# The bias of the last batch as one more product in the PSUM sum

## The chip, the cores and the metric

One core of a Trainium2 chip runs the whole program in one launch. The metric is the device time of the execution in microseconds, taken as the median of several runs. A profile of one execution is given beside it; its times are counted from the start of the profiled span.

## What is computed

There are 16 batches of 512 tokens with 512 channels, in fp32. Two layers are added to the input, one after the other.

```python
# first layer: a weight of rank 30 for each batch
U = (mu @ W_dec + b_dec).reshape(B, IN_DIM + 1, K)
param = einsum('bik,kj->bij', U, V)
x = x + einsum('bsd,bde->bse', x, param[:, :-1]) + param[:, -1][:, None]
# second layer: one 512x512 weight, scaled per batch on both sides
styles = w @ (affine_w * gain).T + affine_b
d = rsqrt(sum((weight * styles) ** 2, axis=2) + 1e-08)
y = einsum('blc,oc->blo', x * styles[:, None], weight)
x = x + clip(y * d[:, None] + bias, -256, 256)
```

## The kernel before

**Tiling.** A batch is four tiles of 128 tokens by 512 channels. TensorE makes the large product of the second layer for a tile in twelve products of 128 rows by 512 columns (`main_tile`): for each of four channel blocks, the high part of x times the high part of the weight, the high part times the low part, and the low part times the high part. All twelve are summed in one PSUM bank. Batches 0 and 1 are treated apart in a first stage, while the decoder weights still arrive. From batch 2 on each engine walks the same loop over batches, `run_steps`, with one `step(b)` for each batch; the order inside a step is written out by hand for every engine, and semaphores tie the engines together.

**One step.** In step b TensorE runs tile 0 of batch b, transposes the input of batch b+1 into `xt_ps` (`transpose_x`, line 808), runs tile 1 with the small product `product_h(b+1)` (line 827) inside it, then tile 2, then the rank products of batch b+1, then tile 3. ScalarE copies the transposed input out of PSUM (`keep_xt`, line 355), and `product_h` reads those copies, one quarter of its 32 products for each of the four copies. VectorE adds the rank products to the input (`make_x1`, line 504), multiplies a tile's sum by d (`scale_y`, line 520) and clips it (line 526). GpSimd adds the bias (line 701) and adds the clipped tile to x1 (line 708). SyncE issues the transfers: the load of the input two batches ahead (line 282), the row of d spread over all partitions (line 285), and the store of a finished batch (line 290).

**The last batch.** In step 15 there is no next batch. GpSimd only finishes tile 3 of batch 14, and VectorE does the whole ending of each tile itself (`end_tile`, lines 626 to 630): add the bias, clip, add to x1. The fourth tile is cut in two halves of 256 columns, in two PSUM banks, so that VectorE can end the first half (line 670 and `end_tile`) while TensorE still makes the second (lines 1026 to 1028).

**SyncE ahead of the loop.** SyncE's queue is in order. Ahead of step 2 it issues 24 small transfers that stack the rank data of batches 0 and 1 (line 268), then the row of d for batch 3 (line 275). Then step 2 begins with the load of batch 4 (line 282), whose transposes TensorE runs in step 3.

Of the kernel before, what the change touches and what calls it, by code (L numbers as in the profile page):

```python
# [20 lines left out]
fp32 = mybir.dt.float32  # L21
# [7 lines left out]
def build(nc, x, cond, w_dec, b_dec, v_mat, weight, bias, affine_w, affine_b, out):  # L29
# [20 lines left out]


    HALVES = (slice(0, C // 2), slice(C // 2, C))
    TILE_STEPS, HALF_STEPS = 3, 4
    EARLY = 2
    LATE_FIRST = 3
    VA_RANKS = (slice(0, RANKS), slice(RANKS, 4 * GR))
# [3 lines left out]
    with ctx:  # L60
        def sb(name, shape, dt=fp32):
            return ctx.enter_context(nc.sbuf_tensor(name, shape, dt))
# [4 lines left out]
        def sem(name):  # L67
            return ctx.enter_context(nc.semaphore(name))
# [24 lines left out]
        style_sq = sb("style_sq", [P, CT, BG])  # L93
        newton = sb("newton", [P, P])
        d_rows = sb("d_rows", [P, P])
        d_dram = nc.dram_tensor("d_dram", [B, C], fp32, kind="Internal").ap()
        d_all = [sb(f"d_all{n}", [P, C]) for n in range(2)]
        bias_all = sb("bias_all", [P, C])
# [14 lines left out]
        late_h = [part[:, :, :].rearrange("p c k -> p (c k)") for part in (vt_hi, vt_lo)]  # L113
        first_x = x1[0]

        slots = [buf[:, :, :, :].rearrange("p m t n -> p (m t n)")[:, 0:7 * C].rearrange("p (t c) -> p t c", t=7)
                 for buf in dec]
        late_y = [[slots[0][:, t, :] for t in range(NT)], [slots[2][:, t, :] for t in range(NT)]]
# [74 lines left out]
        late_clipped = sem("late_clipped")  # L193
        late_done = sem("late_done")
        late_stored = sem("late_stored")

        block = ctx.enter_context(nc.Block())

# [18 lines left out]
        def _(eng):  # L217
# [24 lines left out]
            eng.wait_ge(d_stored, 16 * 4)  # L242
            for b in range(EARLY):
                eng.dma_start(d_all[b][:, :], d_dram[b].partition_broadcast(P)).then_inc(d_loaded[b], 16)
            eng.dma_start(bias_all[:, :], bias.partition_broadcast(P)).then_inc(bias_loaded, 16)

            eng.wait_ge(setup_pe, 3 + CT)
# [25 lines left out]
            eng.wait_ge(second_y_scaled, 1)  # L273
            eng.wait_ge(setup_dve, 17)
            eng.dma_start(d_all[1][:, :], d_dram[3].partition_broadcast(P)).then_inc(d_loaded[1], 16)

            def step(b, last=False):
                half, n = b % 2, b - EARLY
# [39 lines left out]
        def _(eng):  # L318
# [32 lines left out]
            def keep_xt(b, tiles=range(CT)):  # L351
                for c in tiles:

                    eng.wait_ge(xt_done, CT * b + c + 1)
                    eng.activation(xt_at(b, c), xt_ps[:, c, :], ACT.Identity).then_inc(xt_kept, 1)  # L355
# [95 lines left out]
            def step(b, last=False):  # L451
                if last:
                    return
                keep_xt(b + 1)
                stack_h(b + 1)
                split_x1(b + 1)
# [5 lines left out]
        def _(eng):  # L462
# [34 lines left out]
            def make_x1(b, t):  # L497
                half, n = b % 2, b - EARLY
                if t == 0 and n >= 2:

                    eng.wait_ge(out_stored[half], 16 * (n // 2))

                eng.wait_ge(rank_done, NT * n + t + 1)
                eng.tensor_tensor(x1[half][:, t, :], rank_ps[t % 2][:, :], x_in[half][:, t, :], ALU.add)\  # L504
                    .then_inc(x1_made, 1)
# [39 lines left out]

            eng.wait_ge(setup_pe, 10)
            eng.tensor_copy(tab_all[:, :, U0:U0 + 1], h_ps[:, 0:B].unsqueeze(2)).then_inc(setup_dve, 1)

            group1 = slice(GR, 2 * GR)
            eng.wait_ge(setup_act, 13)  # L550
# [72 lines left out]

            def end_tile(half, t, cols, done):

                eng.tensor_tensor(y[:, t, cols], y[:, t, cols], bias_all[:, cols], ALU.add).then_inc(last_step, 1)
                eng.wait_ge(last_step, done + 1)
                eng.tensor_scalar(y[:, t, cols], y[:, t, cols], CLAMP, -CLAMP, ALU.min, ALU.max).then_inc(last_step, 1)
                eng.wait_ge(last_step, done + 2)
                eng.tensor_tensor(x1[half][:, t, cols], x1[half][:, t, cols], y[:, t, cols], ALU.add)\  # L630
                    .then_inc(last_step, 1)

# [5 lines left out]

            def step(b, last=False):
                make_x1(b, 2)  # L640
                scale_y(b, 0)
                make_x1(b, 3)
                if b > EARLY:
                    clip(b - 1, 3)
                if not last:
                    clip(b, 0)
                    late_add_y(b)
                    stack_h(b + 1)
                    scale_y(b, 1)
                    late_add_x(b)  # L650
                    clip(b, 1)
                    scale_y(b, 2)
                    split_x1(b + 1)
                    make_x1(b + 1, 0)
                    make_x1(b + 1, 1)
                    scale_y(b, 3)
                    clip(b, 2)
                    late_clip(b)
                    return

                end_whole_tile(b, 0)
                for t in range(1, NT - 1):
                    scale_y(b, t)
                    end_whole_tile(b, t)

                eng.wait_ge(out_ready, NT * (b - EARLY))
                for n, cols in enumerate(HALVES):

                    eng.wait_ge(last_y_done, n + 1)
                    eng.tensor_tensor(y[:, NT - 1, cols], last_ps[n][:, cols], d_all[b % 2][:, cols], ALU.mult)\  # L670
                        .then_inc(last_step, 1)

                    eng.wait_ge(last_step, TILE_STEPS * (NT - 1) + HALF_STEPS * n + 1)
                    end_tile(b % 2, NT - 1, cols, TILE_STEPS * (NT - 1) + HALF_STEPS * n + 1)
# [5 lines left out]
        def _(eng):  # L680
# [62 lines left out]
            for b, t in LATE:  # L743
                if (b, t) == LATE[-1]:
                    eng.wait_ge(second_y_scaled, 1)
                eng.tensor_tensor(late_y[b][t], late_y[b][t], bias_all[:, :], ALU.add).then_inc(late_biased, 1)
            run_steps(eng, step)


        @block.tensor  # L750
        def _(eng):
# [118 lines left out]
            def main_tile(b, t, between=None, bank=None):  # L870
                half, n = b % 2, NT * (b - EARLY) + t
                if n == 1:

                    eng.wait_ge(second_y_scaled, 1)
                if n >= 2:

                    eng.wait_ge(y_scaled, n - 1)
                toks = slice(t * P, (t + 1) * P)
                bank = bank or y_ps[t % 2][:, :]
                for c in range(CT):  # L880
                    if t == 0:

                        eng.wait_ge(xm_lo_done, CT * b + c + 1)
                    eng.matmul(bank, xm_hi[half][:, c, toks], w_hi[:, c, :], start=c == 0, stop=False)  # L884
                    eng.matmul(bank, xm_hi[half][:, c, toks], w_lo[:, c, :], start=False, stop=False)  # L885
                    last = eng.matmul(bank, xm_lo[half][:, c, toks], w_hi[:, c, :], start=False,  # L886
                                      stop=c == CT - 1)
                    if between and c < CT - 1:
                        between(c)
                last.then_inc(y_done, 1)  # L890
                if between:
                    between(CT - 1)
# [101 lines left out]
            def step(b, last=False):  # L994
                def in_tile_0(c):
                    if c >= 2:
                        rank_tile(b, c)

                def in_tile_1(c):
                    if c == 0:  # L1000
                        late_rank_y(b)
                    if c == 1 and not last:
                        product_h(b + 1)

                def in_tile_2(c):
                    if c == 1:
                        late_rank_x(b)

                main_tile(b, 0, in_tile_0)
                if not last:  # L1010
                    transpose_x(b + 1)
                main_tile(b, 1, in_tile_1)
                main_tile(b, 2, in_tile_2)
                if not last:
                    add_rank(b + 1)
                    rank_tile(b + 1, 0)
                    rank_tile(b + 1, 1)
                    main_tile(b, 3)
                    return

                eng.wait_ge(x1_made, NT * (b - EARLY) + NT - 1)
                eng.wait_ge(y_scaled, NT * (b - EARLY) + NT - 2)
                toks = slice((NT - 1) * P, NT * P)
                for cols, bank in zip(HALVES, last_ps):
                    for c in range(CT):
                        eng.matmul(bank[:, cols], xm_hi[b % 2][:, c, toks], w_hi[:, c, cols], start=c == 0, stop=False)
                        eng.matmul(bank[:, cols], xm_hi[b % 2][:, c, toks], w_lo[:, c, cols], start=False, stop=False)
                        done = eng.matmul(bank[:, cols], xm_lo[b % 2][:, c, toks], w_hi[:, c, cols], start=False,
                                          stop=c == CT - 1)
                    done.then_inc(last_y_done, 1)  # L1030
# [26 lines left out]
```

## Time and profile before

| What | Value |
|---|---|
| Median of 3 runs | 312.39 us (311.68 to 313.2) |
| The profiled execution, own time | 312.65 us |
| Its span, first to last instruction | 310.9 us |
| TensorE busy | 294.6 us (95%) |
| VectorE busy | 213.0 us (69%) |
| GpSimd busy | 167.7 us (54%) |
| ScalarE busy | 124.4 us (40%) |

The time of an execution is its span and what lies around it; here 312.65 - 310.9 = 1.75 us lie around it. Busy shares are means over stages that have different limits, so they don't say what an edit at one place is worth.

### The profile page before, as it was taken

Reading aid. Unit: us, or ns where it says so; the run is one execution under the profiler, and the core shown is the slowest. Engines: PE = TensorE matmul, PEld = TensorE weight load, DVE = VectorE, ACT = ScalarE, POOL = GpSimd, SP = SyncE. Lnnn points to the kernel's source line nnn. Section 1 sums busy time; section 2 is a strip of 40 time slices with the busy share of each in tenths; the row PEclk is TensorE's granted clock in tenths of the full one; section 3 lists DMA queues with packets and bytes.
Section 4 is the critical chain, followed back from the end, with each engine's and each line's share of the span. In section 5 each row is a group of like instructions: output and inputs, shape, how many; then the busy total and the mean of one; then the engine's idle time right before and its main releaser. Section 6 shows DMA issues by size and latency. Waiting matters only on the chain.

```text
span 310.9 us, 4981 instructions
## 1 busy us (share of the span) xinstructions
PE 294.6 (95%) x1931; PEld 228.2 (73%) x1931; DVE 213.0 (69%) x361; ACT 124.4 (40%) x243; POOL 167.7 (54%) x141
## 2 busy tenths in 40 slices
PE   3699999999999999999999999999999999999991
PEld 2675456597778787878887787878787778878881
DVE  0325202077768697988787878889796958686796
ACT  3565416256352433343535344252424243535300
POOL 4000000379655656675848576666758585747540
PEclk9999999999999999999999999999999999999997
DMA  6999999991152715334351917061433744433033
GB/s 159 340 381 390 385 401 384 395 365 42 28 122 95 270 36 173 133 130 149 111 187 43 375 58 272 34 235 71 156 148 138 284 148 171 158 138 152 2 157 114
DMA packets 19660, 58.52 MB, mean 188 GB/s; under 512 B 2536, under 2 KB 11836, under 8 KB 15668
## 3 DMA queue, kind: packets, MB, share of 16 engines
q1 hardware_dynamic: 18640, 57.86, 52.0%
q10 hardware_dynamic: 996, 0.34, 0.7%
q8 instruction: 15, 0.25, 0.3%
q14 instruction: 9, 0.07, 0.1%
HBM read 40.99 MB, written 16.81 MB: 186 GB/s over the span
## 4 chain that ended last, share of the span: by engine, by line
PE 75%; DMA 10%; DVE 8%; issue 2%; POOL 2%; SPq 1%; ACT 0%; DVEq 0%; POOLq 0%
PE y_ps L884 14%; PE y_ps L886 13%; PE y_ps L885 13%; PE xt_ps L808 9%; DMA dec<-in_L_cond_W_dec_dram 5%; PE h_ps L827 4%; PE y_ps L768 3%; PE xt_ps L836 3%; DMA x_in<-in_L_cond_weight_dram 3%; DMA x_in<-in_x_dram 3%; DVE xm_lo L493 2%; PE r_ps L849 2%; PE h_ps L849 2%; DVE y L520 2%; PE xt_ps L884 1%
## 5 line engine op out<-in xcount | busy, mean ns | idle before, releaser
L708 POOL TENSOR_TENSOR x<-x,y 128x512 f32<-128x512 f32 x52 | 67.7, 1305 | 53.5 <-DVE y L526 53.5
L884 PE MATMUL y_ps<-w_hi,xm_hi 128*128 128x512 f32 x224 | 91.3, 408 | 0.4 <-DVE xm_lo L493 0.4
L886 PE MATMUL y_ps<-w_hi,xm_lo 128*128 128x512 f32 x224 | 88.5, 395 | 0.0
L885 PE MATMUL y_ps<-w_lo,xm_hi 128*128 128x512 f32 x224 | 88.4, 395 | 0.0
L701 POOL TENSOR_TENSOR y<-y,bias_all 128x512 f32<-128x512 f32 x52 | 68.1, 1314 | 20.5 <-DVE y L520 20.5
L526 DVE TENSOR_SCALAR y<-y 128x512 f32<-128x512 f32 x52 | 43.1, 835 | 28.1 <-POOL y L701 28.0
L355 ACT ACTIVATE xt<-xt_ps 128x512 f32<-128x512 f32 x60 | 31.7, 604 | 73.1 <-PE xt_ps L808 73.1
L493 DVE SCALAR_TENSOR_TENSOR xm_lo<-xt_ps,tab_all,xm_hi 128x512 fp32r<-128x512 f32 x64 | 43.8, 744 | 20.4 <-ACT xm_hi L372 19.1
L884 PEld LDWEIGHTS y_ps<-w_hi,xm_hi 128*128 128x128 f32 x224 | 42.1, 188 | 12.4 <-issue 2.8
L886 PEld LDWEIGHTS y_ps<-w_hi,xm_lo 128*128 128x128 f32 x224 | 42.0, 188 | 10.3
L885 PEld LDWEIGHTS y_ps<-w_lo,xm_hi 128*128 128x128 f32 x224 | 42.2, 189 | 8.9
L379 ACT ACTIVATE xm_hi<-xt_ps,tab_all 128x512 fp32r<-128x512 f32 x56 | 34.0, 688 | 34.8 <-PE xt_ps L836 34.8
L520 DVE TENSOR_TENSOR y<-y_ps,d_all 128x512 f32<-128x512 f32 x55 | 37.8, 688 | 1.8 <-PE y_ps L886 0.7
L736 POOL TENSOR_TENSOR dec<-y,d_all 128x512 f32<-128x512 f32 x4 | 5.0, 1288 | 51.9 <-DMA d_all<-d_dram 51.9
L363 ACT ACTIVATE h_stack<-h_ps,tab_all 32x128 fp32r<-32x128 f32 x56 | 20.2, 361 | 25.2 <-PE h_ps L827 24.1
L808 PE MATMUL xt_ps<-ident,x_in 128*128 128x128 f32 x240 | 28.7, 273 | 0.3 <-DMA x_in<-in_x_dram 0.3
L808 PEld LDWEIGHTS xt_ps<-ident,x_in 128*128 128x128 f32 x240 | 27.0, 141 | 2.6 <-DMA x_in<-in_x_dram 1.0
L484 DVE SCALAR_TENSOR_TENSOR h_stack<-h_ps,tab_all,h_stack 32x128 fp32r<-32x128 f32 x56 | 19.5, 348 | 8.3 <-ACT h_stack L363 7.0
L504 DVE TENSOR_TENSOR x<-r_ps,x_in 128x512 f32<-128x512 f32 x28 | 19.2, 686 | 3.3 <-PE r_ps L849 3.3
L504 DVE TENSOR_TENSOR x<-h_ps,x_in 128x512 f32<-128x512 f32 x28 | 19.1, 683 | 0.0
L768 PE MATMUL y_ps<-dec,cond_t 128*32 128x510 f32 (+1 forms) x128 | 16.2, 612 | 0.8 <-DMA dec<-in_L_cond_W_dec_dram 0.8
L836 PE MATMUL xt_ps<-h_stack,v_stat 96*128 96x512 f32 x56 | 15.2, 393 | 0.0
(131 smaller groups left out, 306.1 us busy)
## 6 DMA issues: line engine op xcount, KB each, us to landing
x_in<-in_x_dram SPq DMA_DIRECT2D x15, 1024.0 KB, 7.3
dec<-in_L_cond_W_dec_dram SPq DMA_DIRECT2D x14, 1020.0 KB, 14.8
out_dram<-x SPq DMA_DIRECT2D x13, 1024.0 KB, 4.8
d_all<-d_dram SPq DMA_DIRECT2D x16, 256.0 KB, 3.2
dec<-in_L_cond_W_dec_dram SPq DMA_DIRECT2D x2, 540.0 KB, 12.5
x_in<-in_L_cond_weight_dram SPq DMA_DIRECT2D x1, 1024.0 KB, 8.8
x<-in_x_dram SPq DMA_DIRECT2D x1, 1024.0 KB, 12.2
dec<-in_x_dram SPq DMA_DIRECT2D x1, 1024.0 KB, 6.5
```

Of the source, the lines that this page charges most:

```text
L355: eng.activation(xt_at(b, c), xt_ps[:, c, :], ACT.Identity).then_inc(xt_kept, 1)
L379: eng.activation(xm_hi[b % 2][:, c, :], xt_ps[:, c, :], ACT.Identity, scale=tab_all[:, b, S0 + c:S0 + c + 1]).then_inc(xm_hi_done, 1)
L493: eng.scalar_tensor_tensor(xm_lo[b % 2][:, c, :], xt_ps[:, c, :], tab_all[:, b, S0 + c:S0 + c + 1], xm_hi[b % 2][:, c, :].bitcast(fp32), A ...
L504: eng.tensor_tensor(x1[half][:, t, :], rank_ps[t % 2][:, :], x_in[half][:, t, :], ALU.add)\
L520: eng.tensor_tensor(y[:, t, :], y_ps[t % 2][:, :], d_all[half][:, :], ALU.mult)\
L526: eng.tensor_scalar(y[:, t, :], y[:, t, :], CLAMP, -CLAMP, ALU.min, ALU.max).then_inc(clipped, 1)
L701: eng.tensor_tensor(y[:, t, :], y[:, t, :], bias_all[:, :], ALU.add).then_inc(biased, 1)
L708: eng.tensor_tensor(x1[half][:, t, :], x1[half][:, t, :], y[:, t, :], ALU.add).then_inc(out_ready, 1)
L808: last = eng.matmul(xt_ps[:, c, t * P:(t + 1) * P], (source or x_in[b % 2])[:, t, c * P:(c + 1) * P], ident[:, :], is_transpose=True, star ...
L884: eng.matmul(bank, xm_hi[half][:, c, toks], w_hi[:, c, :], start=c == 0, stop=False)
L885: eng.matmul(bank, xm_hi[half][:, c, toks], w_lo[:, c, :], start=False, stop=False)
L886: last = eng.matmul(bank, xm_lo[half][:, c, toks], w_hi[:, c, :], start=False, stop=c == CT - 1)
```

## The change

In the last batch the bias no longer is an operation of VectorE. It becomes a thirteenth product in the PSUM sum of each tile: a block of ones (64 rows by 128 columns) times a block with bias / d in its rows. When VectorE then multiplies the sum by d, the bias comes out. bias / d is kept in two halves, a high one in row 0 and the rest in row 32; the other rows are zero. To make these blocks, other engines get new work, some of it in earlier steps:

- VectorE makes 1/d for all batches in the first stage (one operation of 128x128), multiplies bias by 1/d in step 12 (64x512), and subtracts the high half in step 13 (32x512).
- GpSimd clears the block of 64x512 ahead of step 2.
- SyncE copies the row of 1/d of batch 15 into rows 0 and 32 of that block, in eight transfers of 512 bytes, ahead of step 2's load.
- ScalarE makes the high half and the block of ones at the start of step 12, ahead of `keep_xt(13)`.
- TensorE gets one more product in each of tiles 0 to 2 of batch 15 and one in each half of tile 3.
- `end_tile` loses its add, so its counts of steps go from 3 and 4 to 2 and 3.

```diff
-    TILE_STEPS, HALF_STEPS = 3, 4
+    TILE_STEPS, HALF_STEPS = 2, 3
+    SPLIT_ROWS = 2 * GR
+    BIAS_BATCH = B - 4
...
+        inv_d, bias_by_d = u_rows[0:SPLIT_ROWS, 0:C], u_rows[0:SPLIT_ROWS, C:2 * C]
+        bias_stat, ones_stat = va_stat[0], late_hi[0]
...
+            eng.wait_ge(inv_d_made, 1)
             eng.dma_start(bias_all[:, :], bias.partition_broadcast(P)).then_inc(bias_loaded, 16)
...
             eng.dma_start(d_all[1][:, :], d_dram[3].partition_broadcast(P)).then_inc(d_loaded[1], 16)
+
+            eng.wait_ge(inv_d_zeroed, 1)
+            for row in range(0, SPLIT_ROWS, GR):
+                for g in range(4):
+                    eng.dma_start(inv_d[row:row + 1, g * P:(g + 1) * P], inv_d_rows[g * BG + B - 1:g * BG + B, :])\
+                        .then_inc(inv_d_loaded, 16)
...
+                if b == BIAS_BATCH:
+
+                    eng.wait_ge(bias_divided, 1)
+                    eng.wait_ge(late_rank, 2 * len(LATE))
+                    eng.activation(bias_stat[0:SPLIT_ROWS, :], bias_by_d, ACT.Identity).then_inc(bias_hi_done, 1)
+                    eng.wait_ge(late_stacked[0], 16 * 12)
+                    eng.activation(ones_stat[0:SPLIT_ROWS, :], ident[0:SPLIT_ROWS, :], ACT.Identity, scale=0.0, bias=1.0)\
+                        .then_inc(bias_hi_done, 1)
                 keep_xt(b + 1)
...
+            eng.wait_ge(setup_dve, 12)
+            eng.tensor_tensor(inv_d_rows[:, :], d_rows[:, :], var[:, :], ALU.mult).then_inc(inv_d_made, 1)
...
-                eng.tensor_tensor(y[:, t, cols], y[:, t, cols], bias_all[:, cols], ALU.add).then_inc(last_step, 1)
+                eng.tensor_scalar(y[:, t, cols], y[:, t, cols], CLAMP, -CLAMP, ALU.min, ALU.max).then_inc(last_step, 1)
                 eng.wait_ge(last_step, done + 1)
-                eng.tensor_scalar(y[:, t, cols], y[:, t, cols], CLAMP, -CLAMP, ALU.min, ALU.max).then_inc(last_step, 1)
-                eng.wait_ge(last_step, done + 2)
                 eng.tensor_tensor(x1[half][:, t, cols], x1[half][:, t, cols], y[:, t, cols], ALU.add)\
                     .then_inc(last_step, 1)
...
                 make_x1(b, 2)
+                if b == BIAS_BATCH:
+
+                    eng.wait_ge(inv_d_loaded, 16 * 8)
+                    eng.tensor_tensor(bias_by_d, bias_all[0:SPLIT_ROWS, :], inv_d, ALU.mult).then_inc(bias_divided, 1)
+                if b == BIAS_BATCH + 1:
+
+                    eng.wait_ge(bias_hi_done, 2)
+                    eng.tensor_tensor(bias_stat[GR:2 * GR, :], bias_by_d[GR:2 * GR, :],
+                                      bias_stat[GR:2 * GR, :].bitcast(fp32), ALU.subtract).then_inc(bias_split, 1)
                 scale_y(b, 0)
...
+            eng.wait_ge(u_turned, U_BANKS)
+            eng.memset(inv_d, 0.0).then_inc(inv_d_zeroed, 1)
             run_steps(eng, step)
...
+                if b == B - 1:
+
+                    eng.wait_ge(bias_split, 1)
+                    eng.matmul(bank, ones_stat[0:SPLIT_ROWS, :], bias_stat[0:SPLIT_ROWS, :], start=True, stop=False)
...
-                    eng.matmul(bank, xm_hi[half][:, c, toks], w_hi[:, c, :], start=c == 0, stop=False)
+                    eng.matmul(bank, xm_hi[half][:, c, toks], w_hi[:, c, :], start=c == 0 and b < B - 1, stop=False)
...
                 for cols, bank in zip(HALVES, last_ps):
+                    eng.matmul(bank[:, cols], ones_stat[0:SPLIT_ROWS, :], bias_stat[0:SPLIT_ROWS, cols], start=True,
+                               stop=False)
```

How the change stands on the engines is shown at three places. The first is SyncE's queue at the end of the small transfers and the beginning of step 2. Before:

```order
L268 DMA vt_lo<-late_hi1 32x128 x2
L268 DMA vt_lo<-late_lo1 32x128
L275 DMA d_all1<-d_dram 128x512
L282 DMA x_in0<-in_x_dram 128x2048
L285 DMA d_all0<-d_dram 128x512
```

In the changed kernel, at the same place (the lines have other numbers; `inv_d` is a part of the buffer `u_rows`):

```order
L280 DMA vt_lo<-late_hi1 32x128 x2
L280 DMA vt_lo<-late_lo1 32x128
L287 DMA d_all1<-d_dram 128x512
L292 DMA u_rows<-inv_d_rows 1x16x8 x8
L300 DMA x_in0<-in_x_dram 128x2048
L303 DMA d_all0<-d_dram 128x512
```

Eight transfers stand between the row of d for batch 3 and the load of batch 4. The second place is ScalarE between step 11's last split of x1 and the copies of batch 13's transposed input. Before:

```order
L366 ACTIVATE h_stack<-h_stack 32x512
L379 ACTIVATE xm_hi0<-xt_ps,tab_all 128x512 x4
L355 ACTIVATE xt1<-xt_ps 128x512 x4
L363 ACTIVATE h_stack<-h_ps,tab_all 32x128 x4
L366 ACTIVATE h_stack<-h_stack 32x512
```

In the changed kernel (`bias_stat` is the buffer `va_stat0`, `ones_stat` is `late_hi0`):

```order
L384 ACTIVATE h_stack<-h_stack 32x512
L397 ACTIVATE xm_hi0<-xt_ps,tab_all 128x512 x4
L476 ACTIVATE va_stat0<-u_rows 64x512
L478 ACTIVATE late_hi0<-ident 64x128
L373 ACTIVATE xt1<-xt_ps 128x512 x4
L381 ACTIVATE h_stack<-h_ps,tab_all 32x128 x4
```

Two copies stand ahead of the four of `keep_xt(13)`, and the first of them waits for VectorE's product of step 12. The third place is VectorE's ending of tiles 0 and 1 of batch 15. Before:

```order
L526 TENSOR_SCALAR y<-y 128x512
L626 TENSOR_TENSOR y<-y,bias_all 128x512
L628 TENSOR_SCALAR y<-y 128x512
L630 TENSOR_TENSOR x1_1<-x1_1,y 128x512
L520 TENSOR_TENSOR y<-y_ps1,d_all1 128x512
```

In the changed kernel, with tile 1's ending as well:

```order
L552 TENSOR_SCALAR y<-y 128x512
L654 TENSOR_SCALAR y<-y 128x512
L656 TENSOR_TENSOR x1_1<-x1_1,y 128x512
L546 TENSOR_TENSOR y<-y_ps1,d_all1 128x512
L654 TENSOR_SCALAR y<-y 128x512
```

The add of the bias is gone, so that the clip of tile 0 now follows straight on the clip of batch 14's last tile.

## Rows read from the trace of the kernel before

**Rows 1.** The chain that ended last, shares by engine, from the page.
```profile
PE 75%; DMA 10%; DVE 8%; issue 2%; POOL 2%; SPq 1%; ACT 0%; DVEq 0%; POOLq 0%
```

**Rows 2.** VectorE's timeline at the end: start, us, instruction, [idle before].
```profile
298.15 1.40 DVE L628 TENSOR_SCALAR y<-y 128x512 f32<-128x512 f32 x1
...
300.20 0.68 DVE L520 TENSOR_TENSOR y<-y_ps,d_all 128x512 f32<-128x512 f32 x1
300.92 0.69 DVE L626 TENSOR_TENSOR y<-y,bias_all 128x512 f32<-128x512 f32 x1
301.64 0.43 DVE L628 TENSOR_SCALAR y<-y 128x512 f32<-128x512 f32 x1
302.11 0.69 DVE L630 TENSOR_TENSOR x<-x,y 128x512 f32<-128x512 f32 x1
302.72 0.68 DVE L520 TENSOR_TENSOR y<-y_ps,d_all 128x512 f32<-128x512 f32 x1
...
307.26 0.42 DVE L626 TENSOR_TENSOR y<-y,bias_all 128x256 f32<-128x256 f32 x1
307.72 0.29 DVE L628 TENSOR_SCALAR y<-y 128x256 f32<-128x256 f32 x1
308.05 0.43 DVE L630 TENSOR_TENSOR x<-x,y 128x256 f32<-128x256 f32 x1
```

**Rows 3.** TensorE's timeline: last products of tiles 1, 2 and 3 of batch 15.
```profile
298.41 0.39 PE L886 MATMUL y_ps<-w_hi,xm_lo 128*128 128x512 f32 x1
...
301.21 0.39 PE L886 MATMUL y_ps<-w_hi,xm_lo 128*128 128x512 f32 x1
...
304.06 0.28 PE L1028 MATMUL r_ps<-w_hi,xm_lo 128*128 128x256 f32 x1
```

**Rows 4.** SyncE's queue: the row of d for batch 3, the load of batch 4.
```profile
88.51 0.52 SPq L275 DMA_DIRECT2D d_all<-d_dram  x1
89.07 0.43 SPq L282 DMA_DIRECT2D x_in<-in_x_dram  x1
```

**Rows 5.** Small transfers by line: count, ns of one issue (min/median/max), starts.
```profile
L240 SPq DMA_DIRECT2D d_dram<-d_rows x4: 420/484/2541, 31.0 to 34.6; - x4
L268 SPq DMA_DIRECT2D vt_hi<-late_hi x8: 587/591/605, 73.2 to 79.6; - x8
L325 ACTq DMA_DIRECT2D bdec_last<-in_L_cond_b_dec_dram x4: 269/300/374, 1.8 to 2.7; - x4
```

**Rows 6.** Line 282, issue to landing: all twelve loads, then batch 4's.
```profile
DMA to landing us min/median/max: 6.9/7.1/9.0
DMA to landing us min/median/max: 7.3/7.3/7.3
```

**Rows 7.** TensorE's timeline: transposes of batches 4 and 13.
```profile
97.68 1.91 PE L808 MATMUL xt_ps<-ident,x_in 128*128 128x128 f32 x16
...
247.68 1.97 PE L808 MATMUL xt_ps<-ident,x_in 128*128 128x128 f32 x16 [0.32 <-DMA x_in<-in_x_dram]
```

**Rows 8.** Step 12's timelines: VectorE, GpSimd, ScalarE, TensorE, in this order.
```profile
247.83 0.69 DVE L520 TENSOR_TENSOR y<-y_ps,d_all 128x512 f32<-128x512 f32 x1
...
247.46 1.28 POOL L708 TENSOR_TENSOR x<-x,y 128x512 f32<-128x512 f32 x1 [2.81 <-DVE y L526]
...
248.38 2.07 ACT L355 ACTIVATE xt<-xt_ps 128x512 f32<-128x512 f32 x4 [5.84 <-PE xt_ps L808]
...
250.99 1.08 PE L827 MATMUL h_ps<-xt,u_all 128*32 128x128 f32 x32
```

**Rows 9.** Operations from SBUF to SBUF by line: ns of one, starts, shapes.
```profile
L586 DVE TENSOR_TENSOR va_stat<-x,va_stat x2: 1602/1683/1764, 69.2 to 70.7; 32x512 fp32r<-32x512 f32 x2
L440 ACT ACTIVATE va_stat<-x x3: 627/631/632, 66.3 to 67.6; 32x512 fp32r<-32x512 f32 x3
```

**Rows 10.** TensorE's first transposes; a stretch behind its last product: busy, clock, DMA.
```profile
10.52 3.67 PE L784 MATMUL xt_ps<-ident,x_in 128*128 128x128 f32 x16 [2.77 <-DMA x_in<-in_L_cond_weight_dram]
...
306.50:307.00 0.50, 0.00 (x0) 0.50 0.76 287
```

More of the change, by code:

```diff
@@ L95, in build @@
         d_rows = sb("d_rows", [P, P])
+        inv_d_rows = sb("inv_d_rows", [P, P])
         d_dram = nc.dram_tensor("d_dram", [B, C], fp32, kind="Internal").ap()
@@ L195, in build @@
         late_stored = sem("late_stored")
+        inv_d_zeroed = sem("inv_d_zeroed")
+        inv_d_made = sem("inv_d_made")
+        inv_d_loaded = sem("inv_d_loaded")
+        bias_divided = sem("bias_divided")
+        bias_hi_done = sem("bias_hi_done")
+        bias_split = sem("bias_split")
         block = ctx.enter_context(nc.Block())
@@ L1024, in step @@
                 for cols, bank in zip(HALVES, last_ps):
+                    eng.matmul(bank[:, cols], ones_stat[0:SPLIT_ROWS, :], bias_stat[0:SPLIT_ROWS, cols], start=True,
+                               stop=False)
                     for c in range(CT):
-                        eng.matmul(bank[:, cols], xm_hi[b % 2][:, c, toks], w_hi[:, c, cols], start=c == 0, stop=False)
+                        eng.matmul(bank[:, cols], xm_hi[b % 2][:, c, toks], w_hi[:, c, cols], start=False, stop=False)
                         eng.matmul(bank[:, cols], xm_hi[b % 2][:, c, toks], w_lo[:, c, cols], start=False, stop=False)
```

## The prediction

> **What bounds the kernel now.** I read the chain that ended last first: TensorE carries 75% of it [rows 1], so over most of the span a microsecond in which TensorE stands still is a microsecond of the whole. Then I read VectorE's timeline at the end, since that is where the change takes something away. The reader is to see there that VectorE goes from instruction to instruction with no pause [rows 2], while TensorE's last product ends at 304.06 + 0.28 = 304.34 us [rows 3] and VectorE's last add only at 308.05 + 0.43 = 308.48 [rows 2]. So the end of the kernel is VectorE's: it runs behind TensorE. About 2.4 us lie behind its last add, for the last store (310.9 - 308.48). Third, I read every queue that the preparation of the new operand goes through, because all of that preparation lies in stretches where TensorE is the bound: SyncE's queue ahead of step 2 [rows 4 to 7], and VectorE and ScalarE in step 12 [rows 8, 9].
>
> **The end: what is gained.** Before, a whole tile costs VectorE 0.72 for the scaling (300.20 to 300.92), 0.72 for the bias (300.92 to 301.64), 0.47 for the clip and 0.61 for the add (302.11 to 302.72) [rows 2]. Three bias operations of 0.72 and two of 0.46 (307.26 to 307.72) go, 3.1 us. The clip of tile 0 took 1.40, not 0.43, because it ran into GpSimd's last add of batch 14; as it moves forward against the clip of batch 14 some of that goes as well. But not all of it shows, since TensorE becomes the bound there. Twelve products take 301.21 - 298.41 = 2.80 us, so one more per tile is 0.23, and one per half is 0.12 (24 products from 301.21 to 304.06) [rows 3]. That the new product has only 64 rows gets no reduction: I price it like its neighbours.
>
> Worked through, on the clock of the profile before: tile 1's sum is ready at 298.41 + 0.39 + 2 x 0.23 = 299.26, tile 2's at 301.21 + 0.39 + 3 x 0.23 = 302.29, and VectorE, with 0.72 + 0.47 + 0.61 = 1.80 per tile, waits for both. It begins tile 2 at 302.3 and is free at 304.1. The first half's sum is ready by 303.8, so VectorE begins it at 304.1; a half is 0.45 for the scaling (taken like the bias step), 0.33 for the clip (307.72 to 308.05), 0.34 until it is free: 305.25. The second half's sum is ready at 304.34 + 3 x 0.23 + 2 x 0.12 = 305.27. Then 0.45 + 0.33 + 0.43 end at 306.5, against 308.48: **-1.9 us**, with the same store behind it. Bounds: -1.1 if each new product costs its whole shown length (3 x 0.40 + 2 x 0.28 = 1.8 in place of 0.9); -2.9 if the new products cost TensorE nothing, which their place on its queue excludes.
>
> **Ahead of step 2: what is lost.** SyncE's queue is in order, and eight transfers now stand between the row of d for batch 3 (88.51) and the load of batch 4 (89.07) [rows 4]. That they are small doesn't help the load behind them: each has to be issued. No row shows a transfer of one row into one partition from SyncE. The nearest are a transfer of 16 pieces at 0.42 to 0.48, one of 32 pieces between two SBUF buffers at 0.59, and one of a single row of 120 bytes on ScalarE's queue at 0.27 and up [rows 5]. The new ones are issued as 16 pieces (1x16x8), so I take 0.42, and 0.04 between two issues (88.51 + 0.52 to 89.07): 8 x 0.46 = 3.7 us. The bounds are 8 x 0.31 = 2.5 and 8 x 0.63 = 5.0.
>
> The load's issue so moves from 89.07 to 92.8. It landed 7.3 after its issue, behind the row of d; the shortest of the twelve took 6.9 [rows 6], and with the row of d out of the way I take that: 99.7. The transposes that read it began at 97.68 [rows 7], with slack of 97.68 - 96.37 = 1.3 us. Now they wait, and TensorE with them: **+2.0 us**, from +0.8 (2.5 and 6.9) to +3.7 (5.0 and 7.3). TensorE runs without a break behind this point, and the only wait for a load that is left, 0.32 us in step 12 [rows 7], belongs to a load that is issued by SyncE out of the progress of step 10; it moves along. So nothing gives these 2 us back.
>
> The other early work is free. GpSimd's clearing of 64x512 lies in front of its first add of step 2, for which it waits anyway; 1/d is one small operation in a stage where the decoder's loads decide; the wait that is put in front of the bias load is over long before. If that cover were gone, each would cost half a microsecond at most.
>
> **Step 12: what is lost.** VectorE's product bias times 1/d takes the place of the scaling at 247.83. At that time GpSimd is in its add, 247.46 to 248.74 [rows 8]. Two rows say different things of such a meeting. Line 586, the same kind of operation with both inputs in SBUF, took 1.60 and 1.76 while GpSimd ran back to back [rows 9]; the bias add of 0.69 at 300.92, with GpSimd idle, is what it costs alone [rows 2]. I take the held one, about 0.6 behind GpSimd's end: 249.35. ScalarE's two copies follow, 0.63 [rows 9] and, a quarter as wide, 0.3 (an estimate between 0 and 0.63), so `keep_xt(13)` starts near 250.3 in place of 248.38. Its four copies take 2.07 [rows 8] and end at 252.4. Behind ScalarE's copies TensorE waits: the last quarter of `product_h(13)` ran at 250.99 + 0.75 = 251.74 [rows 8]. **+0.65 us.** If the product isn't held, the copies end at 251.6 and it costs 0; with 0.63 for the second copy as well, 1.0. What else is queued behind VectorE's product (scaling, x1 of tile 3, two clips) is late by 1.5 us and feeds tile 1 and the stacking of h, which have more than that. The subtraction in step 13 meets only the end of an add of GpSimd and has nobody waiting for it until step 15: 0.
>
> In the GPSIMD Engine Reference, Specifications, the Trainium skill says that GpSimd's SBUF interfaces are shared with VectorE, with contention when VectorE's instruction has two SBUF inputs. Line 586 agrees [rows 9]; without that rule the sum would be 0.65 less.
>
> **The sum.** +2.0 + 0.65 - 1.9 = +0.75 us. The profiled execution took 310.9 + 1.75 = 312.65 and would take 313.4; it lies 0.26 above the median, so for the median 312.39 + 0.75 = 313.1 us. That is +0.24%; a difference under 0.5% (1.6 us) can hardly be told from no change here.
>
> **Rivals.**
>
> *TensorE's clock falls in the new wait (slower).* In the wait of step 3 TensorE does nothing for about 2 us. After its last product, which ended at 304.34, the granted clock was 0.50, the 1.2 GHz level, in the stretch from 306.5 to 307.0 [rows 10]. The wait of 0.32 in step 12 had no such effect (its transposes took 1.97, against 1.91) [rows 7]. The new wait is longer than the one and shorter than the other, and the rival holds if it is like the second. The price: 16 transposes that took 3.67 after a wait at the start [rows 10] in place of 1.91, 1.8 us, and up to one tile of products at twice 2.80, 2.8 more: 314.9 to 317.7. I give 0.22. The Trainium skill has this as a rule in TensorE: Matmul & The Clock Gate, section "Why this matters for your kernels": a gap between bursts of matmuls throws the array back to half rate. The end of the trace agrees that a pause lowers the clock; no row here shows it inside the loop.
>
> *The transfers cost what line 268's cost (slower).* They go from SBUF to SBUF as those do. Then the wait is 3.7 and the sum +2.45: 314.8, and 315.2 with ScalarE's upper bound. What speaks against it is that they carry half the pieces. 0.18.
>
> *The load is hidden anyway (faster).* If a single row is issued at 0.27, the load leaves at 91.6, lands at 98.5, and TensorE loses 0.8; if VectorE's product isn't held, step 12 costs 0. Then the end's gain carries: -1.1, 311.3, or 310.5 if the load, with nothing before it, also lands within its slack. 0.12.
>
> **How the numbers follow.** The forecast has 0.48, the rivals 0.22, 0.18 and 0.12. Faster by over 0.5% is most of the last, 0.10; slower by over 0.5% is the first two, 0.40; 0.50 is left for within 0.5%. The range goes from 311.0, inside the faster rival, to 316.5, two thirds up the clock rival. The likeliest case's own range is 312.0 to 314.5.
>
> **What would show it.** In the changed profile: the load of batch 4 issued 3.7 us after the row of d's issue is done, and TensorE waiting some 2 us for it ahead of step 3's transposes; the product of bias and 1/d lasting 1.4 to 1.6; `product_h(13)` waiting for ScalarE; VectorE waiting for TensorE at tiles 1 and 2 of batch 15, and some 1.9 us less from tile 0's sum to the end. A granted clock below 1 in the stretch behind step 3's wait would prove the clock rival. I am wrong if the eight issues together take under 1.3 us, or if that wait is followed by products at half speed.

## The result

The changed kernel is slower: 316.6 us median (315.01 to 317.36, 6 runs) against 312.65 us for the kernel before beside it, a ratio of 1.012 with a 95% interval of 1.0086 to 1.0154. The profiled execution took 315.01 us with a span of 313.2, which is 2.36 more than the profiled execution before. The other five executions took 0.9 to 2.35 us more than this one, and what such an execution holds is found below.

Four places of the trace answer the four terms of the sum. The first is SyncE's queue ahead of step 2 (columns as in [rows 4]):

```profile
88.56 0.52 SPq L287 DMA_DIRECT2D d_all<-d_dram  x1
89.11 5.29 SPq L292 DMA_DIRECT2D u_rows<-inv_d_rows  x8
94.45 0.58 SPq L300 DMA_DIRECT2D x_in<-in_x_dram  x1
```

The eight transfers hold the queue for 5.3 us, and the load of batch 4 leaves at 94.45 in place of 89.07. The next two lines give one issue of such a transfer (min/median/max in ns) and the landing of that load, line 300 here, behind its issue:

```profile
L292 SPq DMA_DIRECT2D u_rows<-inv_d_rows x8: 529/589/932, 89.1 to 93.8; - x8
...
DMA to landing us min/median/max: 5.0/5.0/5.0
```

An issue costs what line 268's cost [rows 5]. But the load lands after 5.0 us and not after 7.3 [rows 6]. Before, it was issued 0.56 us behind the row of d; here the DMA engines moved about 1 GB/s from 92 to 95 us, so it found them almost idle. That this is the reason is likely, but no run shows it. TensorE's timeline shows what is left of it, and the end of the program further down:

```profile
97.46 0.39 PE L886 MATMUL h_ps<-v_stat,h_stack 96*128 96x512 f32 x1
99.46 1.97 PE L845 MATMUL xt_ps<-ident,x_in 128*128 128x128 f32 x16 [1.61 <-DMA x_in<-in_x_dram]
...
102.98 1.08 PE L864 MATMUL h_ps<-xt,u_all 128*32 128x128 f32 x32
...
252.81 1.58 PE L864 MATMUL h_ps<-xt,u_all 128*32 128x128 f32 x32
...
294.64 0.40 PE L927 MATMUL y_ps<-w_hi,xm_lo 128*128 128x512 f32 x1
...
301.95 0.40 PE L927 MATMUL y_ps<-w_hi,xm_lo 128*128 128x512 f32 x1
302.28 0.50 PE L920 MATMUL y_ps<-va_stat,late_hi 64*128 64x512 f32 x1
302.71 0.50 PE L925 MATMUL y_ps<-w_hi,xm_hi 128*128 128x512 f32 x1
303.04 0.39 PE L926 MATMUL y_ps<-w_lo,xm_hi 128*128 128x512 f32 x1
```

The transposes of batch 4 start 1.76 us late (99.46 against 97.46 + 0.24, where the next product would have begun; the 1.61 in brackets counts from the end of that product). In step 12 the products that read the transposed copies take 1.58 where they took 1.08 [rows 8], 0.5 us. And a bias product costs much more than a product: from the last product of tile 1 at 301.95 to the second ordinary one of tile 2 at 303.04 there are 1.09 us, where two products take 0.47. So it costs 0.62, not 0.23: 0.39 more than a product of its own length.

ScalarE in step 12 shows why the copies are late:

```profile
251.15 0.64 ACT L476 ACTIVATE va_stat<-u_rows 64x512 fp32r<-64x512 f32 x1 [6.76 <-DVE u_rows L670]
251.70 0.29 ACT L478 ACTIVATE late_hi<-ident 64x128 fp32r<-64x128 f32 x1
251.90 2.01 ACT L373 ACTIVATE xt<-xt_ps 128x512 f32<-128x512 f32 x4
```

The two new copies stand in front of the four that TensorE waits for. The first of them waits for VectorE's product of bias and 1/d. That product, and the end, in VectorE's timeline:

```profile
249.67 1.45 DVE L670 TENSOR_TENSOR u_rows<-bias_all,u_rows 64x512 f32<-64x512 f32 x1
...
300.82 1.66 DVE L656 TENSOR_TENSOR x<-x,y 128x512 f32<-128x512 f32 x1
302.45 0.69 DVE L546 TENSOR_TENSOR y<-y_ps,d_all 128x512 f32<-128x512 f32 x1
...
305.88 0.69 DVE L546 TENSOR_TENSOR y<-y_ps,d_all 128x512 f32<-128x512 f32 x1 [1.55 <-PE y_ps L927]
...
309.58 0.43 DVE L705 TENSOR_TENSOR y<-r_ps,d_all 128x256 f32<-128x256 f32 x1 [0.60 <-PE r_ps L1071]
...
310.37 0.42 DVE L656 TENSOR_TENSOR x<-x,y 128x256 f32<-128x256 f32 x1
```

VectorE, which never paused here before [rows 2], now stands for 1.55 us at tile 2 and 0.60 us at the last half, and waits for TensorE. At tile 1 it doesn't wait: GpSimd's last add of batch 14, which before held the clip of tile 0, now holds its add for 1.66 us, until 302.48. The last add ends at 310.79, 2.31 later than before. TensorE's last product of batch 14 came at 294.64, also 2.31 later than before (the row of before stood at 292.33). So the last stage takes exactly what it took, and the whole 2.3 us were lost ahead of it: 1.76 + 0.5 and some hundredths.

### The profile page after: what moved, and what is told of

The parts are those of the page before. It is cut to its first block, busy times and chain, and to the rows that moved or that the text cites. A ratio compares the mean times of both kernels' runs of the same rounds, so it can differ in the third digit from the quotient of the medians.

```text
span 313.2 us, 5003 instructions
## 1 busy us (share of the span) xinstructions
PE 298.1 (95%) x1936; PEld 228.7 (73%) x1936; DVE 213.3 (68%) x359; ACT 125.0 (40%) x245; POOL 168.3 (54%) x142
## 4 chain that ended last, share of the span: by engine, by line
PE 71%; DMA 12%; DVE 8%; SPq 2%; POOL 2%; issue 2%; ACT 1%; DVEq 0%; POOLq 0%
PE y_ps L925 15%; PE y_ps L927 14%; PE y_ps L926 14%; DMA dec<-in_L_cond_W_dec_dram 11%; PE xt_ps L845 7%; PE h_ps L864 4%; PE xt_ps L873 3%; DVE xm_lo L519 3%; PE y_ps L805 2%; PE r_ps L886 2%; SPq L234 2%; POOL y L736 2%; DMA x_in<-in_x_dram 2%; PE h_ps L886 2%; PE xt_ps L925 1%
```

## The experiments

Each kernel was timed beside the kernel before on the same chip.

| Kernel | Median, us | Before beside it | Ratio (95% interval) |
|---|---|---|---|
| changed, once more | 316.81 | 312.47 | 1.0135 (1.0112 to 1.0157) |
| 96 rows | 314.77 | 312.47 | 1.0066 (1.0044 to 1.0088) |
| transfers behind the load | 313.22 | 312.47 | 1.0016 (0.9999 to 1.0034) |
| all three alterations | 310.32 | 312.47 | 0.9930 (0.9903 to 0.9957) |
| all three, but 64 rows | 312.66 | 312.69 | 1.0000 (0.9985 to 1.0015) |
| all three, but 65 rows | 309.94 | 312.69 | 0.9924 (0.9900 to 0.9948) |
| 96 rows, transfers behind, copies early | 311.31 | 312.69 | 0.9949 (0.9929 to 0.9968) |
| before, with the eight transfers alone | 315.90 | 312.69 | 1.0094 (1.0063 to 1.0125) |

**The changed kernel once more.** Nothing is edited; the question was what the other executions hold.

> The changed kernel once more, unaltered. Its profiled execution took 315.01 us, its other executions 315.9 to 317.4, so some of them hold 1 to 2.3 us that the first trace doesn't show. Theory (clock): in those the wait for batch 4's load in step 3 lowers TensorE's granted clock, so products behind it run at the 1.2 GHz level; a trace of such an execution shows a granted clock below 1 between 99 and 110 us and a shift of TensorE behind step 3 of 3 to 4 us in place of 1.8. Rival: the executions differ somewhere else (loads at the start, the tail); then the clock is 1.00 between 99 and 110 us in every trace and the shift is 1.8 us. Median expected 316 to 317 us by both.

This profiled execution took 316.84 us. Its stretches (us, TensorE's busy time and instructions, granted clock, share and GB/s of the DMA engines):

```profile
97.00:99.40 2.40, 0.63 (x3) 1.00 0.98 406
99.40:101.00 1.60, 1.36 (x9) 0.74 0.14 51
101.00:103.00 2.00, 2.00 (x10) 0.50 0.31 131
103.00:105.00 2.00, 2.00 (x15) 0.85 1.11 356
105.00:107.00 2.00, 2.00 (x37) 1.00 0.84 258
```

Its TensorE timeline:

```profile
97.25 0.39 PE L886 MATMUL h_ps<-v_stat,h_stack 96*128 96x512 f32 x1
99.64 3.22 PE L845 MATMUL xt_ps<-ident,x_in 128*128 128x128 f32 x16 [2.01 <-DMA x_in<-in_x_dram]
...
104.81 1.08 PE L864 MATMUL h_ps<-xt,u_all 128*32 128x128 f32 x32
```

Behind the wait the granted clock is at 0.50, the 1.2 GHz level, and the 16 transposes take 3.22 us in place of 1.97. From the transposes' start to `product_h` there are 5.17 us, in the first trace 102.98 - 99.46 = 3.52: the lower clock costs 1.65. With the wait of 2.15 (99.64 against 97.25 + 0.24) and step 12's 0.5 that is 4.3, and 316.84 - 312.47 = 4.37 was measured. The clock theory holds for this execution; those without a trace are only likely to be like it. The first trace was of the fastest execution, and its wait left the clock at 1.00 in the same stretches:

```profile
101.00:103.00 2.00, 2.00 (x14) 1.00 0.16 66
```

**96 rows in the bias product.**

```diff
-    SPLIT_ROWS = 2 * GR
+    SPLIT_ROWS = 3 * GR
...
-            for row in range(0, SPLIT_ROWS, GR):
+            for row in range(0, 2 * GR, GR):
```

> The changed kernel with the bias product over 96 rows in place of 64 (the 32 more rows of bias / d are zero, so the sum is the same). Theory: the 64-row product is dear because TensorE goes over to another division of its array for it and back; a 96-row product, like the rank products in the loop, costs what a 128-row one costs. Then tile 1's last product to tile 2's second ordinary product is 0.70 us in place of 1.09, the five products cost 0.9 in place of 2.9 us, and the end comes 1.9 us earlier than in the changed kernel: about 314.7 us. Rival: the price comes from the product being the first of its sum, with other operands than its neighbours; then 96 rows change nothing, 316.6 us.

314.77 us, 2.0 less than the run of the changed kernel beside it. TensorE's timeline, in step 3 and at the start of batch 15:

```profile
99.63 3.67 PE L845 MATMUL xt_ps<-ident,x_in 128*128 128x128 f32 x16 [2.60 <-DMA x_in<-in_x_dram]
...
106.02 1.08 PE L864 MATMUL h_ps<-xt,u_all 128*32 128x128 f32 x32
...
297.72 0.40 PE L927 MATMUL y_ps<-w_hi,xm_lo 128*128 128x512 f32 x1
297.95 0.40 PE L920 MATMUL y_ps<-va_stat,late_hi 96*128 96x512 f32 x1
298.18 0.40 PE L925 MATMUL y_ps<-w_hi,xm_hi 128*128 128x512 f32 x1
298.42 0.39 PE L926 MATMUL y_ps<-w_lo,xm_hi 128*128 128x512 f32 x1
```

Around the bias product there is 0.23 from product to product, as everywhere. It still is the first of its sum and has the same operands, so the rival falls: the rows make the price. Step 3's loss is in this trace too, larger than in the others: the wait is 2.75 us (99.63 against 96.64 + 0.24), as the eight issues held the queue for 6.1 us here, one of them for 1.64, and from the transposes to `product_h` there are 106.02 - 99.63 = 6.39 us. A stretch behind the wait:

```profile
101.00:103.00 2.00, 2.00 (x12) 0.50 0.62 258
```

**The eight transfers behind the load.** The loop of eight issues is moved, unchanged:

```diff
                     eng.dma_start(x_in[half][:, :, :], x_v[b + 2]).then_inc(x_loaded[half], 16)
+                    if b == EARLY:
+                        eng.wait_ge(inv_d_zeroed, 1)
+                        for row in range(0, SPLIT_ROWS, GR):
...
```

> The changed kernel with the eight transfers of 1/d issued behind step 2's load of batch 4 in place of ahead of it. Theory: TensorE's wait of 1.6 us ahead of step 3's transposes is the whole price of the eight transfers and goes, -1.8 us in a trace; and if the clock theory holds, the other executions lose 1 to 2.3 us more and lie closer together, so the median falls from 316.6 to about 313.2. Rival: the eight transfers only move the wait to a later load (batch 5's, issued at 102 us) or the spread has another cause; then the median falls to 314.8 or less far, and the spread stays at 2 us.

313.22 us, 3.6 less than the changed kernel beside it. By the traces above 1.8 to 2.2 of it are the wait, which leaves 1.4 to 1.8 for the clock. The trace has no wait of TensorE in step 3, and the clock is 1.00 in every stretch from 97 to 110 us:

```profile
96.45 0.40 PE L887 MATMUL h_ps<-v_stat,h_stack 96*128 96x512 f32 x1
96.69 1.91 PE L846 MATMUL xt_ps<-ident,x_in 128*128 128x128 f32 x16
```

The wait didn't move on to batch 5's load. One part of the expectation failed: the executions don't lie closer together (312.16 to 314.45), but those of the kernel before spread by 1.75 us as well (311.58 to 313.33), so a spread of 2 us alone is no sign of the clock in step 3; the trace is.

**All three alterations at once**: the two above, and ScalarE's two copies at the end of step 12.

```diff
-                if b == BIAS_BATCH:
...
                 keep_xt(b + 1)
                 stack_h(b + 1)
                 split_x1(b + 1)
+                if b == BIAS_BATCH:
...
```

> The changed kernel with three alterations at once: 96 rows, the eight transfers behind the load of batch 4, and ScalarE's two copies at the end of step 12, behind the split of x1, in place of its beginning. Theory: each of the three losses (1.8 and what the clock adds, 0.5 to 0.65, 1.9) goes and the end keeps its gain of 1.9 us over the kernel before: 310.7 us, 0.6% faster than before. Rival: the bias of VectorE was covered anyway and nothing is gained at the end; then it equals the kernel before, 312.6 us.

310.32 us, 0.7% below the kernel before, with an interval that leaves out 1: the version that beats both. TensorE's product that reads the copies, in its timeline, lasts what it lasted before [rows 8]:

```profile
251.42 1.08 PE L865 MATMUL h_ps<-xt,u_all 128*32 128x128 f32 x32
...
292.76 0.40 PE L928 MATMUL y_ps<-w_hi,xm_lo 128*128 128x512 f32 x1
```

The last add of VectorE's timeline:

```profile
306.60 0.43 DVE L657 TENSOR_TENSOR x<-x,y 128x256 f32<-128x256 f32 x1
```

From the last product of batch 14 to the end of that add there are 307.03 - 292.76 = 14.27 us; before, 308.48 - 292.33 = 16.15. The end gains 1.9, as the prediction reckoned for products at the common price.

**All three, but 64 rows; and 65 rows.** These two differ from the kernel above in one line each.

```diff
-    SPLIT_ROWS = 3 * GR
+    SPLIT_ROWS = 2 * GR          # in the other kernel: 2 * GR + 1
```

> The kernel with all three alterations, but the bias product back at 64 rows. Theory: only the going over between two divisions of the array is left, 0.39 us for each of the five products, 1.95 in all on TensorE, and the end loses about all of its 1.9 us: 312.3 us, equal to the kernel before. Rival: part of what 96 rows gained came from another place (the other alterations cover it); then it stays below 311.5 us.

> The same with 65 rows in the product (one more zero row than in the run beside it). Theory of the division: 65 rows no longer fit a half of the array, so the product runs in the undivided one like its neighbours, and the time is that of 96 rows, 310.3 us, with 0.23 us from product to product around the bias product. Rival: the price goes with the number of rows or with the operand being narrower than its neighbours'; then 65 rows cost nearly what 64 cost, 312.3 us.

312.66 us with 64 rows, the same as before (ratio 1.0000), and 309.94 with 65. TensorE's timeline with 64 rows:

```profile
299.50 0.40 PE L928 MATMUL y_ps<-w_hi,xm_lo 128*128 128x512 f32 x1
299.83 0.50 PE L921 MATMUL y_ps<-va_stat,late_hi 64*128 64x512 f32 x1
300.26 0.50 PE L926 MATMUL y_ps<-w_hi,xm_hi 128*128 128x512 f32 x1
300.59 0.39 PE L927 MATMUL y_ps<-w_lo,xm_hi 128*128 128x512 f32 x1
```

And with 65 rows, in the same view:

```profile
298.03 0.39 PE L928 MATMUL y_ps<-w_hi,xm_lo 128*128 128x512 f32 x1
298.26 0.40 PE L921 MATMUL y_ps<-va_stat,late_hi 65*128 65x512 f32 x1
298.49 0.40 PE L926 MATMUL y_ps<-w_hi,xm_hi 128*128 128x512 f32 x1
```

One row of zeros more takes the gaps of 0.33, 0.43 and 0.33 down to 0.23, and the medians differ by 2.7 us. The end accounts for 1.9 of that: from the last product of batch 14 to the end of the last add there are 307.92 + 0.42 - 292.19 = 16.15 us with 64 rows and 305.32 + 0.43 - 291.49 = 14.26 with 65. The rest lies ahead of batch 15; in the two traces 0.66 of it lies ahead of step 3, where the kernels do the same (97.23 and 96.57 for the product ahead of the transposes), so it isn't owed to the row. Neither the number of rows as such nor being narrower than the neighbours makes the price. What is left is that 64 rows fit one half of the array and 65 don't.

**Copies early.** As the best kernel, with ScalarE's two copies back at the beginning of step 12 (the diff above, undone).

> The kernel with 96 rows and the eight transfers behind the load of batch 4, but ScalarE's two copies back at the beginning of step 12. Theory: TensorE's products of step 12 that read the transposed copies last 1.5 to 1.6 us again in place of 1.08, and the whole is 0.5 us slower than with the copies at the end of the step: 310.8 us. Rival: the wait is given back later in the loop; then the time stays at 310.3 us.

311.31 us. TensorE's timeline has the longer product again:

```profile
249.97 1.52 PE L865 MATMUL h_ps<-xt,u_all 128*32 128x128 f32 x32
```

That is 0.44 us of TensorE's time. The medians differ by 1.4 us from the 65 rows beside it, with intervals that overlap (0.9929 to 0.9968 against 0.9900 to 0.9948). The sign is as expected; the size is read from the trace, and the medians are too coarse to confirm it.

**The kernel before with the eight transfers alone.**

```diff
             eng.dma_start(d_all[1][:, :], d_dram[3].partition_broadcast(P)).then_inc(d_loaded[1], 16)
+            eng.wait_ge(u_turned, U_BANKS)
+            for row in range(0, 2 * GR, GR):
+                for g in range(4):
+                    eng.dma_start(u_rows[row:row + 1, g * P:(g + 1) * P], d_rows[g * BG + B - 1:g * BG + B, :])\
+                        .then_inc(extra_loaded, 16)
```

> The kernel before with nothing of the change but the eight transfers at their place ahead of step 2's load of batch 4; they copy rows of d into a block that nobody reads then. Theory: the eight transfers alone cost what they cost in the changed kernel, 1.8 us for the wait and up to 2.9 us more where TensorE's clock falls in it: 314.3 to 317 us, with executions that lie apart. Rival: the wait in the changed kernel needs the rest of the change too (GpSimd's clearing ahead of it); then 312.5 us.

315.9 us, 3.2 more than the kernel before. TensorE's timeline, with the transposes of step 3 and `product_h`:

```profile
99.94 2.65 PE L816 MATMUL xt_ps<-ident,x_in 128*128 128x128 f32 x16 [2.01 <-DMA x_in<-in_x_dram]
...
105.05 1.08 PE L835 MATMUL h_ps<-xt,u_all 128*32 128x128 f32 x32
```

Its stretch behind the wait:

```profile
101.00:103.00 2.00, 2.00 (x11) 0.51 0.16 66
```

The wait and the lower clock are there with nothing of the bias changed. Eight transfers of 512 bytes, at this place, cost 1% of the kernel.

## Why the prediction missed

It forecast +0.75 us and no measurable change; +4 us and 1.2% slower came out. 316.6 lies at the upper end of its range of 311.0 to 316.5: just above it, or 316.3 and just inside if the 4 us are counted from the 312.39 that it started from. The trace of 316.84 us shows how the 0.75 became 4.3: the end came out 1.9 worse, the clock cost 1.65, and the wait and step 12 were off by 0.15 each, in opposite directions. By its own steps:

- **The end, -1.9: wrong, and the step that failed is one sentence**, "I price it like its neighbours". At 64 rows a bias product costs 0.62 in a tile, and 0.51 in a half (305.38 to 306.24 and 307.38 to 308.12 in TensorE's timeline, against 0.35 and 0.23), 2.9 us in all where 0.9 was reckoned. The end's gain was 0, outside the bounds of -1.1 to -2.9, which held only prices of a product and none of a passage between two kinds. With the price of 0.23 (96 rows) the working gives what was measured, 1.9, though it had VectorE wait for TensorE at tiles 1 and 2, and VectorE waits at tile 2 only. The trace of before had gaps that look like such a passage: where `product_h` with its 32-column blocks follows on full products, TensorE's timeline of the kernel before reads

```profile
282.73 0.40 PE L886 MATMUL y_ps<-w_hi,xm_lo 128*128 128x512 f32 x1
283.05 1.08 PE L827 MATMUL h_ps<-xt,u_all 128*32 128x128 f32 x32
284.06 0.50 PE L884 MATMUL y_ps<-w_hi,xm_hi 128*128 128x512 f32 x1
284.40 0.40 PE L885 MATMUL y_ps<-w_lo,xm_hi 128*128 128x512 f32 x1
```

  with 0.32 ahead and 0.34 behind in place of 0.23. The rank products of 96 rows in the same loop show no such gap, so in the rows of before a product of fewer rows looked harmless. The Trainium skill says in TensorEngine Tiling (Array Packing), section "Tiling Modes", that an array of 64 rows by 128 columns is a configuration of its own and that changing between configurations drains the engine. The runs with 64, 65 and 96 rows agree with it: 0.62, 0.23 and 0.23 us.

- **Ahead of step 2, +2.0: right in size**, 1.76 in the first trace, 2.15 in the next and 2.75 in that of 96 rows, but by luck, as two errors cancel. The eight issues took 5.3 and not 3.7 us, more than the upper bound of 5.0, and the load landed in 5.0, not 6.9. Transfers inside SBUF cost what line 268's cost, the row that had been put aside. The place, the slack and that nothing gives it back were right.

- **The clock: the rival came true.** It had 0.22 and was priced at 1.8 to 4.6 us more. It cost 1.65 us in one trace and 6.39 - 3.52 = 2.87 in another, and nothing in the first. It belonged in the likeliest case: in [rows 10] the clock was down 2.2 us behind the last product (304.34 to 306.5), so that pause was hardly longer than the wait of 2.0 that the sum itself had. That its 314.9 to 317.7 hold the 316.6 is luck in part, as its sum still had the -1.9 of the end. The Trainium skill says in TensorE: Matmul & The Clock Gate, section "Why this matters for your kernels", that long enough gaps between bursts of matmuls put the array back to half rate. It has longer gaps in mind than these, and the measurement decides: behind three of the four waits on record (2.01, 2.01 and 2.60 us) the clock was at 0.50, behind the one of 1.61 us it wasn't.

- **Step 12, +0.65: right.** 0.5 us, by the chain that was named: VectorE's product held to 1.45, ScalarE's copies from 251.90, TensorE's product to 1.58.

- **What was costed at nothing** (clearing, 1/d, the wait for the bias load, the subtraction in step 13) cost TensorE nothing that a trace shows. The subtraction met more than the end of an add, as it took 1.76 us in VectorE's timeline, but nobody waited for it.

The faster rival falls with the eight issues; the rival that they cost as much as line 268's was right on the issue and wrong on the wait.

## What to carry to other kernels

Before a product is put between others, look at how many rows and columns of the array it takes. Here 64 rows, which fit a half, cost 0.39 us on top of the product's own 0.23, and rows of zeros up to 65 or 96 were free; products of 32 rows weren't run. Preparation that is moved out of the way lands on a queue with a reader behind it, so put it behind the transfer or copy that the engine which sets the time waits for next. Where that engine is TensorE, its wait is to be priced with what the clock does after it.

## What the runs showed of the hardware

- A fp32r product of 64 rows by 512 columns among products of 128 rows takes 0.62 us of TensorE's time, one of 65 or 96 rows 0.23.
- A transfer of one row of 512 bytes from one SBUF partition to another holds SyncE's queue for 0.59 us (median of eight; 0.93 to 1.64 for the longest of the eight in four traces), as long as one of 32 rows (0.59).
- A load of 1 MB landed 5.0 us behind its issue when the DMA engines had moved about 1 GB/s in the 3 us around it (92 to 95 us); before, 6.9 was the shortest of line 282's twelve.
- Waits of TensorE of 2.01 (in two traces) and 2.60 us were followed by a granted clock of 0.50 for a few microseconds, one of 1.61 us wasn't. The length alone doesn't decide: behind TensorE's last product in the changed kernel's trace, at 309.55, the clock was still at 1.00 up to 312.5.
- VectorE's operations with two SBUF inputs were held while GpSimd was in an add: the product of bias and 1/d took 1.45 us and the add of tile 0 took 1.66, where the adds of the later tiles took 0.69 with GpSimd idle. A clip, with one SBUF input, was held too before: 1.40 [rows 2] against 0.43.
